# Two more source columns for SyncE and two destination columns for ScalarE in a gather-bound graph layer on one core

## The chip, the cores and the metric

The kernel runs on one core of one Trainium2 chip. The metric is the device time of one execution in microseconds (us), as the median of several runs.

## The reference

`x` has 100,000 nodes of 32 floats, and there are 25,000 edges with `src`, `dst` (sorted) and two heads of 32 edge attributes. The layer is:

```
h        = relu(layernorm(x))
en, ev   = (h @ W2s + b2s)[src], (h @ W2d + b2d)[dst]      # 2 heads x 32
e        = sum(leaky_relu(en + ev, 0.2) * attn, over 32)
alpha    = softmax of e over the edges of one dst          # per head
msg      = softmax(en * edge_attr * alpha, over 32)
g_sum    = sum of msg over the edges of one dst and over the heads
out      = x + (h + g_sum) @ W1 + b1
```

So each node's row is normalised, passed through W1 and written, and for each edge two rows of `x` have to be fetched, one by source and one by destination, and the destination's finished row has to be written again at a place that only the data tell.

## The kernel before

**Edges.** The 25,000 edges lie on 128 partitions by 196 columns (C). The first 64 columns (CA) are block 0, the other 132 block 1. GpSimd fetches one column of rows with one indirect DMA of 128 rows of 128 bytes (line 521), for sources and for destinations, into the tile `ends`, which holds all columns, so that no buffer has to come free. The last four source columns (`SINGLE`) it leaves out: SyncE fetches these row by row, reading four indices of a partition into registers (line 504) and issuing one DMA of 128 bytes for each (line 508), 512 in all. With the gathers done, GpSimd waits for the stores of all node chunks and then scatters the finished rows, a column a DMA (line 585, which is in `store_rows`): the 64 columns of block 0, one DMA of fixes, the 132 of block 1, with another of fixes in its last part.

**Groups.** The edges are worked in 13 groups: eleven of 16 columns, one of 12, one of 8. For each, VectorE sums (line 1070), centres, takes the variance (line 1075) behind ScalarE's square (line 695), and normalises; TensorE transposes and multiplies by the weights; ScalarE and VectorE move products out. The groups 4 to 11 also carry one of eight thirds of block 0 (the last pass: alpha, the second softmax, the run sums, the rows for the scatter, line 1239). The softmax of block 0 stands ahead of group 4. Behind group 12 come the softmax of block 1 and its eleven thirds of 12 columns.

**Nodes.** The 100,000 nodes are 125 partitions by 800 rows, in 13 chunks (M), twelve of 64 rows and one of 32, which share three buffers (`XB`). VectorE sums a chunk at line 1026 and adds the products at line 1045; ScalarE's ReLUs are at line 637 (`node_relu`). `MBEFORE`, 2, says how many chunks come ahead of the first group; group g then carries chunk MBEFORE + g.

**The order.** Each engine runs its instructions in the order written. SyncE loads the first three chunks and the edge attributes, and then for each chunk m waits until it is done, stores it (line 473), waits for that store, loads chunk m + 3 (line 471), and issues its part of the single rows. ScalarE's loop over the groups ends with the ReLUs of the node chunk:

```
for g, (c0, n) in enumerate(GROUPS):
    act.wait_ge(s_ecent, g + 1)                   # 694
    nc.scalar.activation(sqe ..., ACT.Square)     # 695
    ...
    if t is not None:
        third_rows(t)                             # 709
    ...
    if m < M:
        node_relu(m)                              # 713
```

VectorE's last group waits for the gathers of its columns and for all single rows (line 1069).

Of the kernel before, what the change touches and what calls it, by code (L numbers as in the profile page):

```python
# [5 lines left out]
def gnn_kernel(nc, x, src, dst, edge_attr, W1, b1, W2s, b2s, W2d, b2d, attn, out):  # L6
    fp32, bf16, i32 = mybir.dt.float32, mybir.dt.bfloat16, mybir.dt.int32
    ALU, ACT, AX = mybir.AluOpType, mybir.ActivationFunctionType, mybir.AxisListType
    ds = bass.ds

    N, F = x.shape
    E, H, _ = edge_attr.shape
# [9 lines left out]
    EP = 128  # L22
    C = -(-E // EP)
# [8 lines left out]
    EA = 112  # L32
    EARLY = 4

    SINGLE = 4
    SINGLE0 = C - SINGLE
    assert C % G == 0 and CA % G == 0 and 0 < LASTROW <= CB and EARLY <= G

    def block_cols(k):
# [16 lines left out]
    NG = len(GROUPS)  # L56
# [38 lines left out]
    M = len(CHUNKS)  # L95
    XB = 3
    assert N == PN * NN and NN == NU * U

    MBEFORE = 2
    assert M - MBEFORE <= NG - 2  # L100

    x_n = x.rearrange("(p n) f -> p n f", p=PN)
# [6 lines left out]
    with ctx:  # L109
        def sb(name, shape, dt=fp32):  # L110
            return ctx.enter_context(nc.sbuf_tensor(name, shape, dt))
# [4 lines left out]
        def sem(name):  # L116
            return ctx.enter_context(nc.semaphore(name))
# [23 lines left out]
        src_idx = sb("src_idx", [EP, C], i32)  # L141
        dst_idx = sb("dst_idx", [EP, C], i32)
# [11 lines left out]
        close = sb("close", [EP, C])  # L154
        cont_in = sb("cont_in", [EP, C])
        scat_idx = sb("scat_idx", [EP, C], i32)
        fix_f = sb("fix_f", [EP, 2])
        fix_idx = sb("fix_idx", [EP, 2], i32)
        whole = sb("whole", [EP, 4, F])
# [12 lines left out]
        ends = sb("ends", [EP, 2, C, F])  # L172
        base = ends[:, 1, :, :]
# [113 lines left out]

        src_sorted = nc.dram_tensor("src_sorted", [EP * C, 1], i32, kind="Internal").ap()
        dst_sorted = nc.dram_tensor("dst_sorted", [EP * C, 1], i32, kind="Internal").ap()
        attr_sorted = nc.dram_tensor("attr_sorted", [EP * C, HF], fp32, kind="Internal").ap()  # L290

        s_src = [sem(f"s_src{k}") for k in (0, 1)]
        s_dst = [sem(f"s_dst{k}") for k in (0, 1)]
# [11 lines left out]
        s_early = sem("s_early")  # L305
        s_sorted = sem("s_sorted")
        s_single = sem("s_single")
        s_again = sem("s_again")
        s_flag0 = sem("s_flag0")
        s_downs = sem("s_downs")  # L310
# [107 lines left out]
        def gathered(g):  # L418
            c0, n = GROUPS[g]
            early = EARLY if g == 0 else 0  # L420
            single = SINGLE if g == NG - 1 else 0
            return 16 * (2 * (n - early) - single)

        IDX_DMAS = (1, 3 + (PADS > 0))

# [23 lines left out]
        @block.sync  # L449
        def _(sp):  # L450
            load_indices(sp, 0, dst_idx, dst, s_dst)

            sp.wait_ge(s_pads, 1)
            one_row = lambda a, b: dst[a:b].rearrange("(p c) -> p c", p=1)
            sp.dma_start(dst_ext[0:1, 1:CA + 2], one_row(0, CA + 1)).then_inc(s_ext, 16)  # L455
            for k, p0, p1 in ((0, 1, EA + 1), (0, EA + 1, EP), (1, 0, EA), (1, EA, EP - 1)):
                n = COLS[k]
                sp.dma_start(dst_ext[p0:p1, EXT0[k]:EXT0[k] + n + 2],  # L458
                             bass.AP(tensor=dst.tensor, offset=dst.offset + EDGE0[k] + p0 * n - 1, ap=[[n, p1 - p0], [1, n + 2]])
                             ).then_inc(s_ext, 16)  # L460
            sp.dma_start(dst_ext[EP - 1:EP, EXT0[1]:EXT0[1] + LASTROW + 1], one_row(E - LASTROW - 1, E)).then_inc(s_ext, 16)
            sp.dma_start(border[:], dst[EDGE0[1] - 1:EDGE0[1]].rearrange("(a c) -> a c", a=1).to_broadcast([EP, 1])
                         ).then_inc(s_border, 16)

            def move(m, out_of_x):
                u, n = CHUNKS[m]
                for p0, p1 in ((0, PA), (PA, PN)):
                    here = xm[m % XB][p0:p1, 0:n * U, :]
                    there = slice(u * U, (u + n) * U)
                    if out_of_x:  # L470
                        sp.dma_start(here, x_n[p0:p1, there, :]).then_inc(s_load[m % XB], 16)
                    else:
                        sp.dma_start(out_n[p0:p1, there, :], here).then_inc(s_store[m % XB], 16)

            def load_attr(k):
                for p0, p1, n in rows_full(k):
                    e0 = EDGE0[k] + p0 * COLS[k]
                    sp.dma_start(er[p0:p1, COL0[k]:COL0[k] + n, :],
                                 r_e[e0:e0 + (p1 - p0 - 1) * COLS[k] + n, :].rearrange("(p c) j -> p c j", c=n)
                                 ).then_inc(s_attr[k], 16)  # L480
                if k == 1 and PADS:
                    sp.dma_start(er[EP - 1:EP, C - PADS:C, :], r_e[0:PADS, :].rearrange("(p c) j -> p c j", p=1)
                                 ).then_inc(s_attr[1], 16)


            sp.wait_ge(s_w, WEIGHT_DMAS)
            move(0, True)
            load_indices(sp, 1, dst_idx, dst, s_dst)
            load_attr(0)
            for m in range(1, XB):  # L490
                move(m, True)
            load_attr(1)
            for m in range(M):
                u, n = CHUNKS[m]
                sp.wait_ge(s_done, u + n)
                move(m, False)
                if m + XB < M:
                    sp.wait_ge(s_store[m % XB], 32 * (m // XB + 1))
                    move(m + XB, True)
                if m == 0:  # L500
                    sp.wait_ge(s_sorted, 1)
                    sp.wait_ge(s_src[1], 16 * IDX_DMAS[1])
                for p in range(EP * m // M, EP * (m + 1) // M):
                    _, edges = nc.values_load_multi_w_load_instructions(
                        src_idx[p:p + 1, SINGLE0:C], engines=[mybir.EngineType.SP], min_val=0, max_val=N - 1,
                        skip_runtime_bounds_check_because="src has nodes of x")
                    for j, v in enumerate(edges):
                        sp.dma_start(ends[p:p + 1, 0, SINGLE0 + j, :], x[ds(v, 1), :]).then_inc(s_single, 16)

        @block.gpsimd  # L510
        def _(pool):
# [4 lines left out]

            def gather(j, done):
                for side, idx in ((0, src_idx), (1, dst_idx)):
                    if side == 0 and j >= SINGLE0:
                        continue  # L520
                    nc.gpsimd.indirect_dma_start(  # L521
                        ends[:, side, j, :], None, x,
                        bass.IndirectOffsetOnAxis(ap=idx[:, j:j + 1], axis=0)).then_inc(done, 16)
# [78 lines left out]
        def _(act):  # L602
# [28 lines left out]
            def node_relu(m):  # L631
                u0, n = CHUNKS[m]
                for u in range(u0, u0 + n):
                    act.wait_ge(s_tm, u + 1)
                    if u > 1:
                        act.wait_ge(s_om, u - 1)
                    nc.scalar.activation(htm[u % 2][:], ps_tm[:, 0:4 * PN], ACT.Relu).then_inc(s_htm, 1)  # L637
# [9 lines left out]
            def edge_small(g, i):  # L647
# [4 lines left out]
                    act.wait_ge(s_leak, q)  # L652
                nc.scalar.activation(small_s[:, 0:n * HF], ps_s[0:EP, 0:n * HF], ACT.Copy, scale=SLOPE).then_inc(s_small, 1)  # L653

            for m in range(MBEFORE):
                node_square(m)
                node_sqrt(m)
                node_relu(m)

            def softmax_exp(k):  # L660
                for h in range(H):
# [29 lines left out]
            for g, (c0, n) in enumerate(GROUPS):  # L691
                m = MBEFORE + g
                t = third_with(g)
                act.wait_ge(s_ecent, g + 1)
                nc.scalar.activation(sqe[:, :, 0:n, :], xce[:, :, 0:n, :], ACT.Square).then_inc(s_esq, 1)
                act.wait_ge(s_evar, g + 1)
                nc.scalar.activation(stde[:, 0:2 * n], vare[:, 0:2 * n], ACT.Sqrt, scale=1.0 / F, bias=eps[0:EP, :]).then_inc(s_estd, 1)
                if m < M:
                    node_square(m)
                if t is not None:  # L700
                    third_exp(t)
                for i in range(len(UNITS[g])):
                    edge_relu(g, i)
                if m < M:
                    node_sqrt(m)
                for i in range(len(UNITS[g])):
                    edge_small(g, i)
                if t is not None:
                    third_rows(t)
                if g == GA - 1:  # L710
                    softmax_exp(0)
                if m < M:
                    node_relu(m)

            softmax_exp(1)
            act.wait_ge(s_between, 2)
# [161 lines left out]
        def _(dve):  # L878
# [176 lines left out]
            def edge_norm(g):  # L1055
# [11 lines left out]
                dve.wait_ge(s_gather[g], gathered(g))  # L1067
                if g == NG - 1:
                    dve.wait_ge(s_single, 16 * EP * SINGLE)
                V.reduce_sum(by_side(sume), a, AX.X).then_inc(s_esum, 1)  # L1070
                dve.wait_ge(s_esum, t)
                V.scalar_tensor_tensor(ac, every(sume), -1.0 / F, a, ALU.mult, ALU.add).then_inc(s_ecent, 1)
# [275 lines left out]
```

## Time and profile before

| | |
|---|---|
| median of 3 runs | 749.14 us (748.39 to 749.42) |
| profiled execution, time | 749.23 us |
| profiled execution, span | 747.6 us |
| GpSimd busy | 562.0 us, 75% |
| VectorE busy | 487.7 us, 65% |
| TensorE busy | 313.8 us, 42% |
| ScalarE busy | 183.5 us, 25% |

The span runs from the first to the last instruction of the profiled execution; the time also holds what lies around them. Busy time is that of the engines' own work. Instructions that load registers or issue DMAs on SyncE and ScalarE do not count as busy, though nothing else can start on that engine meanwhile.

### The profile page before, as it was taken

The numbers are of one execution on the slowest core, as the hardware profiler recorded it, in microseconds if no ns is written. First come the engines' busy times: TensorE is split into PE (matmuls) and PEld (weight loads), VectorE is DVE, ScalarE is ACT, GpSimd is POOL, SyncE is SP. The second block draws the span as 40 slices with busy tenths as digits, with TensorE's granted clock in tenths as the row PEclk, the third lists the DMA queues.
The fourth block names the chain that finished last, engine by engine and source line by source line (L and its number), as shares of the span: only waits on it lengthen the run. The fifth ranks groups of instructions, "written<-read, shape, count | busy, mean of one in ns | idle before, by whom it ended". The sixth has DMA issues, their size and how long they took to land.

```text
span 747.6 us, 7698 instructions
## 1 busy us (share of the span) xinstructions
PE 313.8 (42%) x1873; PEld 251.4 (34%) x1873; DVE 487.7 (65%) x751; ACT 183.5 (25%) x278; POOL 562.0 (75%) x592
## 2 busy tenths in 40 slices
PE   0055558565446464745547374554213122217100
PEld 0054346454234453544436263442101111117000
DVE  4854887867685969596876777865776656662000
ACT  0312223212142333323242424312212222220000
POOL 6777777777777777777777777777777777677777
PEclk9995698695668878686969697866555555555555
DMA  1897234134131323222131212100000000000000
GB/s 36 257 258 157 69 70 124 39 99 123 14 104 34 83 55 82 57 69 69 26 84 14 69 14 69 42 10 8 8 9 9 12 12 11 10 12 13 12 12 10
DMA packets 27331, 42.33 MB, mean 57 GB/s; under 512 B 14326, under 2 KB 23779, under 8 KB 24029
## 3 DMA queue, kind: packets, MB, share of 16 engines
q1 hardware_dynamic: 6104, 32.30, 15.1%
q0 software_dynamic: 18752, 9.00, 7.9%
q10 hardware_dynamic: 2430, 0.54, 0.3%
q8 instruction: 15, 0.25, 0.1%
q14 instruction: 30, 0.25, 0.1%
HBM read 26.39 MB, written 16.04 MB: 57 GB/s over the span
## 4 chain that ended last, share of the span: by engine, by line
POOL 73%; issue 25%; POOLq 1%; DMA 0%; SPq 0%; DVE 0%; PE 0%
POOL ends L521 48%; POOL out_dram L585 25%; POOLq L585 1%; DMA dst_ext<-in_dst_dram 0%; SPq L458 0%; POOLq L533 0%; DVE cont L898 0%; SPq L430 0%; DVE downs L900 0%; SPq L455 0%; PE ps_te L729 0%; DVE unsorted L902 0%; POOLq L534 0%; POOLq L596 0%; POOLq L582 0%
## 5 line engine op out<-in xcount | busy, mean ns | idle before, releaser
L585 POOL DMA_INDIRECT out_dram<-ends,scat_idx x196 | 191.1, 975 | 62.4 <-issue 62.1
L521 POOL DMA_INDIRECT ends<-in_x_dram,dst_idx x196 | 186.6, 952 | 59.7 <-issue 59.7
L521 POOL DMA_INDIRECT ends<-in_x_dram,src_idx x192 | 181.7, 946 | 60.4 <-issue 57.9
L775 PE MATMUL ps_te<-ident,xce 128*128 128x128 f32 x98 | 27.5, 435 | 139.4 <-DVE xce L1080 122.6
L754 PE MATMUL ps_om<-w_blocks,htm 128*125 128x128 f32 x400 | 73.3, 310 | 0.0
L775 PEld LDWEIGHTS ps_te<-ident,xce 128*128 128x128 f32 x98 | 17.5, 217 | 146.6 <-DVE xce L1080 125.0
L754 PEld LDWEIGHTS ps_om<-w_blocks,htm 128*125 128x125 f32 x400 | 62.6, 198 | 0.0
L800 PE MATMUL ps_te<-ident,ends 128*128 128x128 f32 x49 | 15.7, 394 | 96.2 <-ACT ends L683 91.6
L741 PE MATMUL ps_tm<-ident,xcm 125*128 125x125 f32 x200 | 34.3, 299 | 46.1 <-DVE xcm L1037 35.2
L1045 DVE TENSOR_TENSOR xm<-ps_om,xm 125x512 f32<-125x512 f32 x50 | 32.6, 684 | 22.7 <-PE ps_om L754 22.7
L637 ACT ACTIVATE htm<-ps_tm 128x500 f32<-128x500 f32 x50 | 29.4, 588 | 70.4 <-PE ps_tm L741 70.4
L753 PE MATMUL ps_om<-bias_parts,ones 128*125 128x128 bf16 x200 | 45.3, 227 | 1.8 <-DVE xm L1045 1.8
L1088 DVE TENSOR_TENSOR leak<-ps_s,small_s 128x512 f32<-128x512 f32 (+1 forms) x25 | 16.8, 674 | 42.4 <-ACT small_s L653 42.3
L842 PE MATMUL ps_s<-w2s_blocks,hte 128*128 128x256 f32 x98 | 44.1, 546 | 0.0
L741 PEld LDWEIGHTS ps_tm<-ident,xcm 125*128 125x128 f32 x200 | 25.4, 155 | 50.3 <-issue 22.8
L842 PE MATMUL ps_s<-w2d_blocks,hte 128*128 128x256 f32 x98 | 41.7, 518 | 0.0
L800 PEld LDWEIGHTS ps_te<-ident,ends 128*128 128x128 f32 x49 | 7.3, 190 | 100.8 <-ACT ends L683 94.6
L653 ACT ACTIVATE small_s<-ps_s 128x512 f32<-128x512 f32 (+1 forms) x25 | 14.7, 589 | 100.7 <-PE ps_s L842 100.7
L1032 DVE TENSOR_REDUCE varm<-sqm 125x64 f32<-125x2048 f32 (+1 forms) x13 | 28.6, 2203 | 8.5 <-ACT sqm L624 8.5
L807 PE MATMUL ps_b<-w_blocks,ut 128*128 128x128 f32 x98 | 27.5, 414 | 13.3 <-ACT ut L689 13.3
L624 ACT ACTIVATE sqm<-xcm 125x2048 f32<-125x2048 f32 (+1 forms) x13 | 24.0, 1844 | 34.6 <-DVE xcm L1029 34.6
L1239 DVE TENSOR_TENSOR ends<-ps_b,ends 128x256 f32<-128x256 f32 (+1 forms) x30 | 11.2, 374 | 32.0 <-PE ps_b L807 32.0
(199 smaller groups left out, 824.1 us busy)
## 6 DMA issues: line engine op xcount, KB each, us to landing
xm<-in_x_dram SPq DMA_DIRECT2D x12, 896.0 KB
out_dram<-xm SPq DMA_DIRECT2D x12, 896.0 KB
ends<-in_x_dram SPq DMA_DIRECT2D x512, 0.1 KB
er<-in_edge_attr_2x_dram SPq DMA_DIRECT2D x1, 3696.0 KB
ends<-in_x_dram,dst_idx POOLq DMA_INDIRECT x196, 2.5
out_dram<-ends,scat_idx POOLq DMA_INDIRECT x196, 2.1
ends<-in_x_dram,src_idx POOLq DMA_INDIRECT x192, 2.5
er<-in_edge_attr_2x_dram SPq DMA_DIRECT2D x1, 2048.0 KB, 10.4
```

Of the source, the lines that this page charges most:

```text
L521: nc.gpsimd.indirect_dma_start(ends[:, side, j, :], None, x, bass.IndirectOffsetOnAxis(ap=idx[:, j:j + 1], axis=0)).then_inc(done, 16)
L585: nc.gpsimd.indirect_dma_start(out, bass.IndirectOffsetOnAxis(ap=idx, axis=0), of, None, bounds_check=N - 1, oob_is_err=False).then_inc(s_ ...
L624: nc.scalar.activation(sqm[:, 0:n, :], xcm[:, 0:n, :], ACT.Square).then_inc(s_msq, 1)
L637: nc.scalar.activation(htm[u % 2][:], ps_tm[:, 0:4 * PN], ACT.Relu).then_inc(s_htm, 1)
L741: t = nc.tensor.transpose(ps_tm[:, g * PN:(g + 1) * PN], flat(xcm[:, a:a + G, :]), ident[0:PN, 0:PN])
L753: nc.tensor.matmul(o, ones[:, 0:PN], biased("b1"), start=True, stop=False)
L754: mm = nc.tensor.matmul(o, htm[u % 2][:, g * PN:(g + 1) * PN], w1_blocks[:], start=False, stop=True)
L775: t = nc.tensor.transpose(ps_te[:, o * EP:(o + 1) * EP], flat(xce[:, side, c + a * G:c + (a + 1) * G, :]), ident[0:EP, 0:EP])
L807: mm = nc.tensor.matmul(ps_b[0:EP, a * G * F:(a + 1) * G * F], ut[:, a * EP:(a + 1) * EP], w1_blocks[:], start=True, stop=True)
L842: mm = nc.tensor.matmul(o, rows_t[a], w[:], start=False, stop=f == len(factors) - 1)
L1032: V.reduce_sum(varm[:, 0:n], sq, AX.X).then_inc(s_mvar, 1)
L1045: V.tensor_tensor(o, ps_om[u % 2][0:PN, :], o, ALU.add).then_inc(s_done, 1)
```

## The change

`SINGLE` becomes 6, so two more source columns are SyncE's (768 rows). A new `SINGLE_DST` of 2 gives the last two destination columns to ScalarE (256 rows). The lists of the nodes for both go through DRAM into partition 0, so that one read brings 24 values (four edges' six) to SyncE, or 16 (eight edges' two) to ScalarE. SyncE writes and reads these lists ahead of its loop, fetches one of 14 shares there, and another behind each chunk. ScalarE fetches one or two batches of 16 rows at the end of its part of each group but the last. `MBEFORE` becomes 4. GpSimd leaves out the four columns.

```diff
-    SINGLE = 4
+    SINGLE = 6
     SINGLE0 = C - SINGLE
+    AT_ONCE = 4
+
+    SINGLE_DST = 2
+    SINGLE_DST0 = C - SINGLE_DST
+    DST_AT_ONCE = 8
...
-    MBEFORE = 2
+    MBEFORE = 4
...
             load_attr(1)
+
+            sp.wait_ge(s_sorted, 1)
+            sp.wait_ge(s_dst[1], 16 * IDX_DMAS[1])
+            sp.dma_start(dst_single.rearrange("(p c) w -> p (c w)", c=SINGLE_DST), dst_idx[:, SINGLE_DST0:C]).then_inc(s_single_dst_idx, 16)
+            sp.wait_ge(s_single_dst_idx, 16)
+            sp.dma_start(single_dst_idx[0:1, 0:EP * SINGLE_DST], dst_single.rearrange("(a p) w -> a (p w)", a=1)
+                         ).then_inc(s_single_dst_idx, 16)
+            sp.wait_ge(s_src[1], 16 * IDX_DMAS[1])
+            sp.dma_start(src_single.rearrange("(p c) w -> p (c w)", c=SINGLE), src_idx[:, SINGLE0:C]).then_inc(s_single_idx, 16)
+            sp.wait_ge(s_single_idx, 16)
+            sp.dma_start(single_idx[0:1, 0:EP * SINGLE], src_single.rearrange("(a p) w -> a (p w)", a=1)).then_inc(s_single_idx, 16)
+            sp.wait_ge(s_single_idx, 32)
+
+            def fetch_rows(share):
+                for q in range(EP // AT_ONCE * share // (M + 1), EP // AT_ONCE * (share + 1) // (M + 1)):
+                    n = AT_ONCE * SINGLE
+                    _, nodes = nc.values_load_multi_w_load_instructions(
+                        single_idx[0:1, q * n:(q + 1) * n], engines=[mybir.EngineType.SP], min_val=0, max_val=N - 1,
...
+                    for i, v in enumerate(nodes):
+                        p, j = q * AT_ONCE + i // SINGLE, SINGLE0 + i % SINGLE
+                        sp.dma_start(ends[p:p + 1, 0, j, :], x[ds(v, 1), :]).then_inc(s_single, 16)
+
+            fetch_rows(0)
             for m in range(M):
...
                     move(m + XB, True)
-                if m == 0:
-                    sp.wait_ge(s_sorted, 1)
-                    sp.wait_ge(s_src[1], 16 * IDX_DMAS[1])
-                for p in range(EP * m // M, EP * (m + 1) // M):
...
+                fetch_rows(m + 1)
...
-                    if side == 0 and j >= SINGLE0:
+                    if j >= (SINGLE0, SINGLE_DST0)[side]:
                         continue
...
+            def fetch_rows(g):
+                parts = EP // DST_AT_ONCE
+                for q in range(parts * g // (NG - 1), parts * (g + 1) // (NG - 1)):
+                    n = DST_AT_ONCE * SINGLE_DST
+                    _, nodes = nc.values_load_multi_w_load_instructions(
+                        single_dst_idx[0:1, q * n:(q + 1) * n], engines=[mybir.EngineType.Activation], min_val=0, max_val=N - 1,
...
+                    for i, v in enumerate(nodes):
+                        p, j = q * DST_AT_ONCE + i // SINGLE_DST, SINGLE_DST0 + i % SINGLE_DST
+                        act.dma_start(base[p:p + 1, j, :], x[ds(v, 1), :]).then_inc(s_single_dst, 16)
...
                 node_relu(m)
+            act.wait_ge(s_single_dst_idx, 32)
...
                 if m < M:
                     node_relu(m)
+                if g < NG - 1:
+                    fetch_rows(g)
...
                     dve.wait_ge(s_single, 16 * EP * SINGLE)
+                    dve.wait_ge(s_single_dst, 16 * EP * SINGLE_DST)
```

## Rows read from the trace of the kernel before

In these rows PE is TensorE, PEld its weight loads, DVE VectorE, ACT ScalarE, POOL GpSimd and SP SyncE; a q behind the name is the engine's instruction queue.

**Rows 1.** The page: the span, busy time by engine, the chain that ended last.

```profile
span 747.6 us, 7698 instructions
PE 313.8 (42%) x1873; PEld 251.4 (34%) x1873; DVE 487.7 (65%) x751; ACT 183.5 (25%) x278; POOL 562.0 (75%) x592
...
POOL 73%; issue 25%; POOLq 1%; DMA 0%; SPq 0%; DVE 0%; PE 0%
```

**Rows 2.** Timeline of GpSimd: start, duration (us), operation, idle time before.

```profile
486.12 0.94 POOL L521 DMA_INDIRECT ends<-in_x_dram,dst_idx  x1 [0.30 <-issue]
487.37 0.94 POOL L521 DMA_INDIRECT ends<-in_x_dram,dst_idx  x1 [0.30 <-issue]
...
490.31 1.01 POOL L585 DMA_INDIRECT out_dram<-ends,scat_idx  x1 [0.30 <-issue]
...
573.88 0.97 POOL L585 DMA_INDIRECT out_dram<-ends,scat_idx  x1 [0.30 <-issue]
```

**Rows 3.** Line 1070, a group's first instruction: ns min/median/max, starts; waits in us, times.

```profile
L1070 DVE TENSOR_REDUCE ps_few<-ends x13: 694/1218/1229, 73.0 to 505.1; 128x32 f32<-128x1024 f32 x11, 128x24 f32<-128x768 f32 x1, 128x16 f32<-128x512 f32 x1
...
  DMA ends<-in_x_dram,dst_idx: 8.5, 3
  DMA ends<-in_x_dram: 2.2, 1
```

**Rows 4.** Timeline of VectorE: the first rows of block 1.

```profile
540.35 0.42 DVE L1239 TENSOR_TENSOR ends<-ps_b,ends 128x256 f32<-128x256 f32 x1 [1.97 <-PE ps_b L807]
```

**Rows 5.** Timeline of VectorE: where node chunks 0 and 1 begin.

```profile
28.78 2.29 DVE L1026 TENSOR_REDUCE ps_few<-xm 125x64 f32<-125x2048 f32 x1
...
52.36 2.28 DVE L1026 TENSOR_REDUCE ps_few<-xm 125x64 f32<-125x2048 f32 x1
```

**Rows 6.** Timeline of SyncE's queue: loads (L471), stores (L473), single rows (L508).

```profile
21.17 0.76 SPq L471 DMA_DIRECT2D xm<-in_x_dram  x2
...
67.06 0.76 SPq L471 DMA_DIRECT2D xm<-in_x_dram  x2
...
95.55 22.45 SPq L508 DMA_DIRECT2D ends<-in_x_dram  x40
118.05 0.77 SPq L473 DMA_DIRECT2D out_dram<-xm  x2
123.16 0.77 SPq L471 DMA_DIRECT2D xm<-in_x_dram  x2
```

**Rows 7.** Stretches: us, busy time by engine, granted clock, DMA share, GB/s.

```profile
28.00:52.50 24.50, 9.94 (x64) 9.39 (x64) 13.22 (x13) 5.89 (x7) 18.52 (x20) 1.00 1.05 284
407.60:446.30 38.70, 18.48 (x103) 14.91 (x103) 30.30 (x39) 12.30 (x18) 29.26 (x32) 0.78 0.19 40
446.30:479.10 32.80, 19.10 (x112) 15.35 (x110) 25.68 (x40) 11.06 (x17) 24.88 (x27) 0.84 0.20 45
```

**Rows 8.** DMA issues: size, and us from issue to landing.

```profile
dst_idx<-in_dst_dram SPq DMA_DIRECT2D x1, 32.0 KB, 1.9
```

**Rows 9.** Lines 504 and 508, SyncE's single rows: ns min/median/max, starts.

```profile
L504 SPq TENSOR_LOAD <-src_idx x128: 548/563/1460, 67.9 to 501.8; - x128
...
L508 SPq DMA_DIRECT2D ends<-in_x_dram x512: 224/225/938, 68.7 to 503.8; - x171
```

**Rows 10.** Timeline of ScalarE and VectorE from group 6 to group 7.

```profile
325.46 0.59 ACT L637 ACTIVATE htm<-ps_tm 128x500 f32<-128x500 f32 x1 [1.15 <-PE ps_tm L741]
328.32 1.06 ACT L695 ACTIVATE sqe<-xce 128x1024 f32<-128x1024 f32 x1 [2.28 <-DVE xce L1072]
...
333.00 1.21 DVE L1075 TENSOR_REDUCE vare<-sqe 128x32 f32<-128x1024 f32 x1
```

**Rows 11.** Timeline of ScalarE's queue: its own DMAs at the start.

```profile
0.88 0.40 ACTq L430 DMA_DIRECT2D src_idx<-in_src_dram  x1
...
5.26 0.53 ACTq L611 DMA_DIRECT2D attn_all<-in_L_gnn_attn_dram  x1
...
8.23 1.49 ACTq L433 DMA_DIRECT2D src_idx<-in_src_dram  x1
```

More of the change, by code:

```diff
@@ L156, in gnn_kernel @@
         scat_idx = sb("scat_idx", [EP, C], i32)
+        single_idx = sb("single_idx", [1, EP * SINGLE], i32)
+        single_dst_idx = sb("single_dst_idx", [1, EP * SINGLE_DST], i32)
         fix_f = sb("fix_f", [EP, 2])
@@ L289, in gnn_kernel @@
         dst_sorted = nc.dram_tensor("dst_sorted", [EP * C, 1], i32, kind="Internal").ap()
+        dst_single = nc.dram_tensor("dst_single", [EP * SINGLE_DST, 1], i32, kind="Internal").ap()
+        src_single = nc.dram_tensor("src_single", [EP * SINGLE, 1], i32, kind="Internal").ap()
         attr_sorted = nc.dram_tensor("attr_sorted", [EP * C, HF], fp32, kind="Internal").ap()
@@ L307, in gnn_kernel @@
         s_single = sem("s_single")
+        s_single_idx = sem("s_single_idx")
+        s_single_dst = sem("s_single_dst")
+        s_single_dst_idx = sem("s_single_dst_idx")
         s_again = sem("s_again")
@@ L421, in gathered @@
             single = SINGLE if g == NG - 1 else 0
-            return 16 * (2 * (n - early) - single)
+            single_dst = SINGLE_DST if g == NG - 1 else 0
+            return 16 * (2 * (n - early) - single - single_dst)
         IDX_DMAS = (1, 3 + (PADS > 0))
@@ L492, in _ @@
             load_attr(1)
+            sp.wait_ge(s_sorted, 1)
[14 more added lines that the diff above has]
+                        single_idx[0:1, q * n:(q + 1) * n], engines=[mybir.EngineType.SP], min_val=0, max_val=N - 1,
+                        skip_runtime_bounds_check_because="src has nodes of x")
+                    for i, v in enumerate(nodes):
+                        p, j = q * AT_ONCE + i // SINGLE, SINGLE0 + i % SINGLE
+                        sp.dma_start(ends[p:p + 1, 0, j, :], x[ds(v, 1), :]).then_inc(s_single, 16)
+            fetch_rows(0)
             for m in range(M):
@@ L499, in _ @@
                     move(m + XB, True)
-                if m == 0:
-                    sp.wait_ge(s_sorted, 1)
-                    sp.wait_ge(s_src[1], 16 * IDX_DMAS[1])
-                for p in range(EP * m // M, EP * (m + 1) // M):
[L504 to L508, printed above, removed]
+                fetch_rows(m + 1)
         @block.gpsimd
@@ L653, in edge_small @@
                 nc.scalar.activation(small_s[:, 0:n * HF], ps_s[0:EP, 0:n * HF], ACT.Copy, scale=SLOPE).then_inc(s_small, 1)
+            def fetch_rows(g):
[4 more added lines that the diff above has]
+                        single_dst_idx[0:1, q * n:(q + 1) * n], engines=[mybir.EngineType.Activation], min_val=0, max_val=N - 1,
+                        skip_runtime_bounds_check_because="dst has nodes of x")
+                    for i, v in enumerate(nodes):
+                        p, j = q * DST_AT_ONCE + i // SINGLE_DST, SINGLE_DST0 + i % SINGLE_DST
+                        act.dma_start(base[p:p + 1, j, :], x[ds(v, 1), :]).then_inc(s_single_dst, 16)
             for m in range(MBEFORE):
```

## The prediction

> **What bounds the kernel now.** I read the page of the profile first: GpSimd is busy 562.0 of 747.6 us, and the chain that ended last is 73% GpSimd and 25% "issue", with nothing else on it [rows 1]. The timeline of GpSimd says what that "issue" is: each gather takes 0.94 us and the next starts 1.25 us after it started, with 0.30 us between, right up to the last gather, and of the scatters behind them 65 start in the 83.6 us from 490.31 to 573.88, 1.29 us each [rows 2]. So GpSimd never waits for data, and each indirect DMA that leaves it is worth 1.25 us as long as the others keep up.
>
> How far do the others lag? VectorE starts its 13 groups at 73.0 to 505.1 us, and in all of it waited three times for a gather, 8.5 us, and once, 2.2 us, for SyncE's single rows [rows 3]. So VectorE's own chain fills some 421 of those 432 us (432.1 - 8.5 - 2.2): it is a second bound beside GpSimd. What saves it is the order of the scatters: GpSimd first writes 64 columns and a fix of the first block (490.31 to 573.88 us), and only then needs rows of the second block, whose first are there at 540.77 us (540.35 + 0.42) [rows 2, 4]. The reserve is 573.88 - 540.77 = 33 us. From the start of the last group (505.1) to those rows it takes 35.7 us.
>
> The time is the profiled execution's, 749.23 us, for a span of 747.6, so 1.6 us lie around it; the median of the runs is 749.14, the same.
>
> **Part 1, GpSimd.** Two source columns and two destination columns leave it: 4 x 1.25 = **5.0 us** less. Its first scatter could start at 485.3 and it would ask for the second block's rows at 568.9.
>
> **Part 2, the start (MBEFORE 4, and SyncE's rows ahead of its first store).** VectorE begins chunk 0 at 28.78 and chunk 1 at 52.36: 23.6 us a chunk; the first group starts 20.6 us behind the last of them [rows 3, 5]. Four chunks make 28.8 + 3 x 23.6 + 20.6 = 120 us. But chunk 3 reuses the buffer of chunk 0, so it needs the store of chunk 0 and then its own load, and both now stand behind new work on SyncE. That is: two small DMAs to DRAM and two back, waited for. The loads ahead of them in the queue are 9.5 MB by their shapes (three chunks of 1.02 and 6.4 of edge attributes), which at 284 GB/s from 21.2 us are through at about 55 us, and certainly by 67 us, when the store of chunk 0, issued behind them, had landed [rows 6, 7]. I take 60, and 2 us for each of the three hops behind it, as the 32 KB of destinations landed 1.9 us after their issue [rows 8]: SyncE is free at 66 us. Its 48 rows of share 0: one issues 40 rows in 22.45 us with 9 register loads of 0.65 between them (0.563 and gaps), so a row is 0.415 us [rows 6, 9]. A load of 24 values instead of 4 is not in the trace: 0.65 us if it costs what a load of four does, 3.9 if each four cost one load; I take 1.4, nearer the lower end, which is the row's own. Two batches of 24 are 2 x (10.0 + 1.4) = 23 us (21 to 28). The store goes at 89, its landing takes 5.1 us (118.05 to 123.16), the load of chunk 3 is there at about 100. So the first group starts at 120 to 128; I take **123**, 50 us later than before. Chunk 4's load is then a few us late for group 0 as well, +6 over the first groups (0 to 25).
>
> **Part 3, the groups.** Two node chunks fewer lie in them. A group with a whole chunk takes 38.7 us, one with half a chunk 32.8 [rows 7]: a chunk is 11.8 us, two are 23.6. The chain is 421 - 24 = 397 us, and as VectorE is now behind the gathers no wait for them is left. Without ScalarE's fetches the last group would start at 123 + 6 + 397 = 526, its rows be there at 562, 7 us ahead of need. The reserve of 33 is thus spent before ScalarE issues a row.
>
> **Part 4, ScalarE's fetches.** 256 rows in 16 batches of 16; over 12 hand-overs eight have one batch and four have two. They stand at the end of ScalarE's work of a group and ahead of its square of the next, in order. What is queued behind: the square, on which VectorE's variance waits, and the whole group behind that. The hand-over from group 6 to 7: ScalarE's last ReLU ends at 326.05, the square takes 1.06 us, and VectorE comes to the variance at 333.00 [rows 10]. **The slack is 333.00 - 326.05 - 1.06 = 5.9 us**; I use it for all twelve. A row: around the DMA stand 0.19 us of register work (0.415 - 0.225, the DMA's own median on SyncE [rows 9]). The DMA itself on ScalarE isn't shown for such rows. From below it is SyncE's 0.225; from above the 0.53 of ScalarE's own DMAs (0.40 the first of them); one of one row took even 1.49, behind eight others [rows 11]. I take 0.36, the middle: 0.55 us a row (0.41 to 0.74). A load of 16 values: 0.65 to 2.6 us, taken as 1.1. One batch is 16 x 0.55 + 1.1 = 9.9 us (7.2 to 14.4), two are 19.8. The delay is what is over the slack: 8 x (9.9 - 5.9) + 4 x (19.8 - 5.9) = **88 us** (44 to 160). The two new waits cost nothing: ScalarE's for its list of indices is met at 66 us, long before its first group, and VectorE's for the destinations' rows ends some 2 us behind the last batch, while the square behind that batch is late anyway. SyncE's 32 batches are 365 us of issuing, with 13 stores and 10 landings between them some 430, so its rows are done well before 614. Nothing later takes the delay back: behind the square the group's order is fixed, and the other idle time of VectorE sits behind the same chain.
>
> **The sum.** Last group at 526 + 88 = 614, first rows of the second block at 650. GpSimd, ready at 568.9, stands 81 us. From the first of those scatters to the end of the span it took 747.6 - 573.88 = 173.7 us [rows 1, 2]. 650 + 0.3 + 173.7 + 1.6 = **826 us**. With the lower ends of ScalarE's costs it is 781; with the upper ones 526 + 160 = 686, which makes 897, and 920 if SyncE's loads are at their upper end too.
>
> A rule of the Trainium skill speaks against this change harder than the rows do. The trace has 0.563 us for a load of four registers [rows 9], 0.14 each. The page "Runtime: NRT & Kernel Launch", section "Instruction fetch mechanics", has such loads at some 200 ns per register, bulk or not; an estimate by that page makes a load of 16 3.2 us and the time about 860.
>
> **The rivals.**
> Register loads cost by the register. Worked from the row, 0.14 us each: 24 are 3.4 us, 16 are 2.3. A batch of ScalarE is 11.1, delays are 16 x 11.1 - 12 x 5.9 = 107 us, and SyncE's shares grow by 4 to 6 us each, which makes chunks 4 to 6 late by some 12 more: 857 us. For it: nothing between four and sixteen is shown. Against: the same. The Trainium skill's rule above goes this way.
> ScalarE issues as fast as SyncE, 0.41 us a row with a cheap load: 44 us of delay, 781 us. For it: its first DMA took 0.40, less than its others; against: even that is above SyncE's 0.225 [rows 9, 11].
> **The other side: the hand-over hides the fetches.** Its place is that same slack. The delays must stay under the 7 us of reserve, so 16 x batch - 71 < 7, a batch under 4.9 us, a row under 0.27 us. Then GpSimd never stops: 749.2 - 5.0 = 744 us. Against: the register work and SyncE's own DMA are already 0.415. For: the slack could be larger than I read at one hand-over, or VectorE's start earlier.
> The delays come near 12 us and eat just the gain: 749.
>
> **Chances.** The forecast's mechanism at about 0.55 us a row (790 to 850) has 0.58; dear loads or dear DMAs (850 to 900) 0.2; a cheap ScalarE (755 to 790) 0.13; hidden 0.07; no change 0.02. A measurement of this kernel can tell 0.2%, 1.5 us, from no change. 80% range: 778 to 880, which takes in the mechanism's range, most of the dear and some of the cheap case. Faster 0.07, same 0.02, slower 0.91.
>
> **What would show it.** VectorE's first group at about 123 us (load of chunk 3 landing near 100); one or two batches of row DMAs on ScalarE between its last ReLU and its square, each some 10 us, with VectorE idle ahead of its variance by 4 us and by 14; groups of 43 and more us with no wait for a gather at all; the last group at about 614; a stop of GpSimd ahead of its scatters, as it now waits for the stores of the last chunk too, and again ahead of the second block. It is wrong if ScalarE's square starts on time, or if GpSimd's scatters still begin at 485 and run through. If the last group starts near 614 but the parts differ, the terms and not the mechanism are off.

## The result, and the profile after

The changed kernel takes 801.17 us (median of 4 runs, 800.20 to 802.04) against 748.80 for the kernel before in the same measurement: a ratio of 1.070 (95% interval 1.069 to 1.071). It is 52 us slower. The forecast was slower, 826 us, in a range of 778 to 880.

The page of the changed kernel: busy time by engine, the chain that ended last, and one group of instructions (busy us, mean ns, idle time before it and what ended it).

```profile
span 799.0 us, 9157 instructions
...
PE 314.4 (39%) x1873; PEld 253.3 (32%) x1873; DVE 490.2 (61%) x751; ACT 183.7 (23%) x278; POOL 557.3 (70%) x588
...
POOL 7%; DVE 7%; issue 3%; PE 3%; ACT 3%; POOLq 0%
...
L1120 DVE TENSOR_REDUCE vare<-sqe 128x32 f32<-128x1024 f32 (+2 forms) x13 | 15.0, 1156 | 40.5 <-ACT sqe L737 40.4
```

Against [rows 1], the busy times are the same within 3 us, but for GpSimd's four DMAs, in 51 us more of span; the row DMAs that SyncE and ScalarE have in addition do not count as busy. TensorE's granted clock over the span is 0.677 for 0.698 before, and its busy time 314.4 us for 313.8, so the loss does not lie there. The chain that ended last no longer is GpSimd all the way: the part of it that the page follows, 23% of the span, runs through VectorE, TensorE and ScalarE too. GpSimd's timeline shows where its time went.

```profile
482.93 0.95 POOL L551 DMA_INDIRECT ends<-in_x_dram,dst_idx  x1 [0.30 <-issue]
497.95 1.01 POOL L615 DMA_INDIRECT out_dram<-ends,scat_idx  x1 [14.07 <-DMA out_dram<-xm]
...
576.46 0.97 POOL L615 DMA_INDIRECT out_dram<-ends,scat_idx  x1 [6.52 <-DVE ends L1284]
...
625.44 0.97 POOL L615 DMA_INDIRECT out_dram<-ends,scat_idx  x1 [37.81 <-DVE ends L1284]
```

It gathers as before and is done at 483.9 us, where [rows 2] has the first scatter start at 490.31. Then it stops three times: for the store of the last node chunk, for the last rows of block 0, and for the first of block 1. Each stop less the usual 0.30 us: 13.8 + 6.2 + 37.5 = 57.5 us. **748.8 - 5.0 + 57.5 = 801.3 us**, which is the result.

All three stops are VectorE's lateness. Its groups, line 1115 for [rows 3]'s line 1070, start at

```profile
L1115 DVE TENSOR_REDUCE ps_few<-ends x13: 695/1217/1219, 127.0 to 588.1; 128x32 f32<-128x1024 f32 x11, 128x24 f32<-128x768 f32 x1, 128x16 f32<-128x512 f32 x1
```

and these are its new waits (engine, line, by whom: us in total, times, the longest):

```profile
DVE vare L1120 <- ACT sqe L737: 40.4, 9, 9.8
DVE ps_few L1070 <- DMA xm<-in_x_dram: 25.1, 5, 11.6
DVE ps_few L1115 <- DMA ends<-in_x_dram: 9.8, 1, 9.8
```

The first is ScalarE's square, late behind the row DMAs. The second is node chunks that SyncE loaded late (6.45 us of it ahead of the first group). The third is the wait for ScalarE's rows ahead of the last group; their last DMA is issued at 586.7. Waits for gathers are gone: VectorE is behind them throughout.

The hand-over from group 6 to 7, the place of [rows 10], on ScalarE:

```profile
415.22 0.59 ACT L667 ACTIVATE htm<-ps_tm 128x500 f32<-128x500 f32 x1 [1.15 <-PE ps_tm L785]
416.57 6.31 ACTq L694 DMA_DIRECT2D ends<-in_x_dram  x16
422.92 1.06 ACT L737 ACTIVATE sqe<-xce 128x1024 f32<-128x1024 f32 x1 [7.12 <-issue]
```

Sixteen rows and their register load stand where ScalarE had waited 2.28 us. The square starts 7.5 us behind VectorE's start of the group (415.40) instead of 2.5, and VectorE waits 1.4 us for it; with two batches it waits 9 to 10. The hand-overs to groups 10 and 11 cost nothing, as the slack there is larger; the one to group 8 costs 5.3 with a single batch (last section). On SyncE's queue, the start:

```profile
28.14 0.35 SPq L510 DMA_DIRECT2D dst_single<-dst_idx  x1
66.31 0.22 SPq L512 DMA_DIRECT2D single_dst_idx<-dst_single  x1
...
72.44 21.76 SPq L528 DMA_DIRECT2D ends<-in_x_dram  x48
94.26 0.77 SPq L487 DMA_DIRECT2D out_dram<-xm  x2
99.38 0.77 SPq L485 DMA_DIRECT2D xm<-in_x_dram  x2
```

The first small DMA waits 38 us for its landing, the loads being ahead of it. The first store goes at 94.26, the load of chunk 3 at 99.38.

### The profile page after: what moved, and what is told of

Same layout as the page of the kernel before. It is cut to its first block and busy times, and to the rows that moved or that the text cites. A ratio compares the mean times of both kernels' runs of the same rounds, so it can differ in the third digit from the quotient of the medians.

```text
span 799.0 us, 9157 instructions
## 1 busy us (share of the span) xinstructions
PE 314.4 (39%) x1873; PEld 253.3 (32%) x1873; DVE 490.2 (61%) x751; ACT 183.7 (23%) x278; POOL 557.3 (70%) x588
## 5 line engine op out<-in xcount | busy, mean ns | idle before, releaser
L551 POOL DMA_INDIRECT ends<-in_x_dram,dst_idx x194 | 183.5, 946 | 59.2 <-issue 59.2
L551 POOL DMA_INDIRECT ends<-in_x_dram,src_idx x190 | 179.9, 947 | 59.7 <-issue 57.6
L798 PE MATMUL ps_om<-w_blocks,htm 128*125 128x128 f32 x400 | 76.7, 319 | 0.0
L785 PE MATMUL ps_tm<-ident,xcm 125*128 125x125 f32 x200 | 36.8, 315 | 79.0 <-DVE xcm L1081 68.1
L798 PEld LDWEIGHTS ps_om<-w_blocks,htm 128*125 128x125 f32 x400 | 65.5, 206 | 0.0
L1089 DVE TENSOR_TENSOR xm<-ps_om,xm 125x512 f32<-125x512 f32 x50 | 33.0, 685 | 40.7 <-PE ps_om L798 40.7
L1070 DVE TENSOR_REDUCE ps_few<-xm 125x64 f32<-125x2048 f32 (+1 forms) x13 | 28.7, 2207 | 25.1 <-DMA xm<-in_x_dram 25.1
L1133 DVE TENSOR_TENSOR leak<-ps_s,small_s 128x512 f32<-128x512 f32 (+1 forms) x25 | 16.9, 675 | 43.4 <-ACT small_s L683 43.2
L737 ACT ACTIVATE sqe<-xce 128x1024 f32<-128x1024 f32 (+2 forms) x13 | 13.1, 1007 | 129.5 <-issue 94.4
L886 PE MATMUL ps_s<-w2s_blocks,hte 128*128 128x256 f32 x98 | 41.5, 517 | 0.0
L1120 DVE TENSOR_REDUCE vare<-sqe 128x32 f32<-128x1024 f32 (+2 forms) x13 | 15.0, 1156 | 40.5 <-ACT sqe L737 40.4
L886 PE MATMUL ps_s<-w2d_blocks,hte 128*128 128x256 f32 x98 | 39.4, 494 | 0.0
```

The lines of the kernel that those rows point to most:

```text
L551: nc.gpsimd.indirect_dma_start(ends[:, side, j, :], None, x, bass.IndirectOffsetOnAxis(ap=idx[:, j:j + 1], axis=0)).then_inc(done, 16)
L785: t = nc.tensor.transpose(ps_tm[:, g * PN:(g + 1) * PN], flat(xcm[:, a:a + G, :]), ident[0:PN, 0:PN])
L798: mm = nc.tensor.matmul(o, htm[u % 2][:, g * PN:(g + 1) * PN], w1_blocks[:], start=False, stop=True)
L886: mm = nc.tensor.matmul(o, rows_t[a], w[:], start=False, stop=f == len(factors) - 1)
L1070: V.reduce_sum(summ[:, 0:n], a, AX.X).then_inc(s_msum, 1)
L1089: V.tensor_tensor(o, ps_om[u % 2][0:PN, :], o, ALU.add).then_inc(s_done, 1)
```

## The experiments

A measure that serves for all of them is the stretch from VectorE's first group to its last (from the row of the groups' first instruction); it holds the groups' own work and every delay in them.

**1. Without ScalarE's rows.**

```diff
-                    if j >= (SINGLE0, SINGLE_DST0)[side]:
+                    if side == 0 and j >= SINGLE0:
...
-                if g < NG - 1:
-                    fetch_rows(g)
...
-                    dve.wait_ge(s_single_dst, 16 * EP * SINGLE_DST)
```

> The changed kernel without ScalarE's rows: GpSimd gathers all 196 destination columns again, everything else stays (six source columns on SyncE, MBEFORE 4, the lists through DRAM). My theory: ScalarE's fetches cost the 40.4 us that VectorE waits for the square and the 9.8 us ahead of its last group. Without them the last group starts at 588 - 50 = 538 us, or some us later where VectorE then meets SyncE's loads earlier; the first rows of block 1 are there at 574 to 580, GpSimd asks for them at 571.4: 750 to 757 us. Rival, the start alone is the cause (four chunks ahead, SyncE's rows ahead of its first store): the time stays within 10 us of 801.

Measured: 754.11 us, ratio 1.008 (1.006 to 1.010). The groups' starts and GpSimd's only stop ahead of a block:

```profile
L1111 DVE TENSOR_REDUCE ps_few<-ends x13: 682/1218/1221, 125.5 to 538.7; 128x32 f32<-128x1024 f32 x11, 128x24 f32<-128x768 f32 x1, 128x16 f32<-128x512 f32 x1
```

```profile
576.39 0.97 POOL L614 DMA_INDIRECT out_dram<-ends,scat_idx  x1 [5.45 <-DVE ends L1280]
```

The stretch is 413.2 us here and 461.1 in the changed kernel: ScalarE's rows are worth 48 us of it. What is left, 754 instead of 746, is the start and SyncE's late loads.

**2. ScalarE's rows alone**, in the kernel before: `SINGLE` 4, `MBEFORE` 2, SyncE's loop as it was.

> The kernel before with ScalarE's rows alone: two destination columns on ScalarE at the end of its groups, SINGLE 4, MBEFORE 2, SyncE's rows as before (the destinations' list goes through DRAM behind the load of chunk 3). My theory: the same waits for the square come back, about 40 us, but the reserve of 33 us is there to meet them and the waits for gathers (8.5 us) go: the first group starts at 73 to 76 us, the last at 535 to 545, block 1's rows are there at 571 to 581, GpSimd asks at 571.4: 747 to 757 us. Rival, the hand-over delay alone makes the loss of 52 us: near 790 or more.

Measured: 787.40 us, ratio 1.052 (1.046 to 1.058). The expectation missed by 30 us, and so did the reason. VectorE's groups start at 74.7 to 558.5 us, the last 14 later than I had allowed (it waits 52.0 us for the square, not 40). Block 1 caused no stop all the same, because GpSimd had lost 40 us before it. The whole loss is that one stop, at another place:

```profile
485.60 0.94 POOL L541 DMA_INDIRECT ends<-in_x_dram,dst_idx  x1 [0.30 <-issue]
526.64 1.01 POOL L605 DMA_INDIRECT out_dram<-ends,scat_idx  x1 [40.09 <-DMA out_dram<-xm]
```

With `MBEFORE` 2 the last node chunk lies in group 10, and GpSimd may not scatter before that chunk is stored. There are thus two deadlines: the last chunk's store at some 485 us, block 1's rows at 569.

**3. The change with MBEFORE 2.**

```diff
-    MBEFORE = 4
+    MBEFORE = 2
```

> The changed kernel with MBEFORE 2 in place of 4, nothing else. My theory: VectorE's first group starts at 73 us and not 127, and two more chunks (23.6 us) lie in the groups; the net is 30 us earlier, less some 5 to 10 for chunks that SyncE now loads late: the last group starts at 560 to 570 and the time is 770 to 780 us. Rival, the number of chunks ahead does not matter because the sum of the work is the same: 795 to 805. Rival, SyncE's late loads become the bound of the early groups and take all of it back: 795 or more.

Measured: 786.81 us, ratio 1.050 (1.048 to 1.052); over my 770 to 780, under the rivals' 795. The last group starts at 563.7, as expected; the stop of 44.4 us is again that for the last chunk's store. So `MBEFORE` 4 costs 24 us at the one deadline and wins 30 at the other; in sum the change with `MBEFORE` 2 is 14 us faster (786.8 for 801.2).

**4. ScalarE's batches at another place**, between its two copies of `ps_s`.

```diff
                 for i in range(len(UNITS[g])):
                     edge_small(g, i)
+                    if i == 0 and g < NG - 1:
+                        fetch_rows(g)
...
-                if g < NG - 1:
-                    fetch_rows(g)
```

> The changed kernel with ScalarE's batches at another place in the same group: between its two copies of ps_s (before L653), where it waited 8.8 us for TensorE in the group I read, instead of at the end. A batch is 7.2 us, so eight groups of one batch hide it and four of two are late by some 5 us each: the 50 us of waits become about 20, and the time is 765 to 780 us. Rival, any place on ScalarE costs the same because the chain has no room: near 800.

Measured: 814.93 us, ratio 1.088 (1.086 to 1.090): worse, where I had expected better. The stretch grows from 461.1 to 477.1 us. VectorE's wait for the copy, 43.2 us in all in the changed kernel, is

```profile
L1133 DVE TENSOR_TENSOR leak<-ps_s,small_s 128x512 f32<-128x512 f32 (+1 forms) x25 | 16.9, 675 | 113.8 <-ACT small_s L683 113.8
```

I had read the 8.8 us of ScalarE's waiting in one group and taken them for all. They exist in groups 4 to 8, which carry both a third and a node chunk: there groups 4, 6 and 7 with one batch take 40.0, 38.9 and 39.9 us, as without rows (38.5, 39.8, 38.8 in experiment 1). In groups 0 to 3 and 9 to 11 the same place has less, and a single batch costs 3 to 6 us. A double one costs 12 to 14 in groups 5, 8 and 11, and 4 in group 2, where VectorE waits for a node chunk in experiment 1. Not every place costs the same, so the rival falls too: what counts is the slack of that place in that group.

**5. SyncE's first store and load ahead of its new work.**

```diff
-            sp.wait_ge(s_sorted, 1)
...
-            fetch_rows(0)
             for m in range(M):
...
+                if m == 0:
+                    sp.wait_ge(s_sorted, 1)
...
-                fetch_rows(m + 1)
+                fetch_rows(m)
```

> The changed kernel with one thing moved on SyncE: the store of chunk 0 and the load of chunk 3 go first, the lists and the first share of rows behind them (13 shares instead of 14). My theory: SyncE's lateness costs VectorE 7 us at the first group's start (127 against 120) and the 18 to 25 us it waits for chunk loads; both go. The last group starts near 563 and not 588, block 1's rows are there at 599, the wait for the last store goes, and the time is 770 to 778 us. Rival, the lateness is covered by the waits for ScalarE that follow: 795 or more.

Measured: 779.13 us, ratio 1.041 (1.038 to 1.044), 1 us over the range. The groups start at 121.0 to 565.0, the wait for chunk loads falls from 25.1 to 2.5 us, that for the square stays at 40.7. Put right alone, SyncE's order takes 22 us off the 801; ScalarE's rows taken out alone take 47 off (experiment 1). The two do not add up to the loss of 52, because the reserve of 33 us meets a part of either once the other is gone.

**6. Both mended.** SyncE as in 5, and ScalarE's rows in 32 batches of 8, where it waits anyway.

```diff
-    DST_AT_ONCE = 8
+    DST_AT_ONCE = 4
+    PRE = 1
+    AT_SQUARE = (1,) * 9 + (0,) * 3
+    BETWEEN = (0,) * 4 + (2,) * 4 + (1,) + (0,) * 3
+    AT_END = (1,) * 12
...
```

(batches behind the ReLUs of chunks 2 and 3; between square and root; between the two copies of `ps_s`; at the group's end)

> The same SyncE order as in e5_sp_order, and ScalarE's rows in 32 batches of 8, one at a time where ScalarE waits anyway: behind the ReLUs of chunks 2 and 3, between the square and the root in groups 0 to 8, between the two copies of ps_s in groups 4 to 8 (two in 4 to 7, one in 8), and one at each group's end. A batch is 8 x 0.376 + 0.78 = 3.8 us, under the 5.9 us of slack at the end and the 4.9 and 8.8 us of waiting at the two other places. My theory: no delay or under 15 us in all, the last group starts at 520 to 533, GpSimd never stops and the four columns are worth 5 us: 743 to 746 us. Rival, ScalarE has no room in the chain anywhere: every us of its 100 us of rows comes back and the time stays over 770.

Measured: **744.67 us, ratio 0.9932 (0.9918 to 0.9945)**, 0.7% faster than the kernel before. The same hand-over, from group 6 to 7:

```profile
377.24 3.19 ACTq L698 DMA_DIRECT2D ends<-in_x_dram  x8
380.48 1.06 ACT L745 ACTIVATE sqe<-xce 128x1024 f32<-128x1024 f32 x1 [3.53 <-issue]
381.44 3.17 ACTq L698 DMA_DIRECT2D ends<-in_x_dram  x8
384.88 0.32 ACT L749 ACTIVATE stde<-vare,eps 128x32 f32<-128x32 f32 x1 [3.34 <-DVE vare L1133]
```

Both batches fit: ScalarE still waits for VectorE ahead of the root. The stretch is 402.5 us, the last group starts at 524.9, and all that is left of the stops is 1.0 us for the last store.

**7. MBEFORE 4 alone**, in the kernel before.

> The kernel before with MBEFORE 4 alone. My theory: the first group starts at 120 us instead of 73 and the last at 518 to 525 instead of 505, the reserve of 33 us takes it, GpSimd does not stop: 748 to 751 us. Rival, the four chunks ahead are themselves a part of the loss: over 755.

Measured: 749.83 us, ratio 1.000 (0.999 to 1.001). The groups start at

```profile
L1070 DVE TENSOR_REDUCE ps_few<-ends x13: 684/1218/1219, 121.3 to 516.8; 128x32 f32<-128x1024 f32 x11, 128x24 f32<-128x768 f32 x1, 128x16 f32<-128x512 f32 x1
```

The last group is 12 us later than in [rows 3], the reserve takes it, and the undisturbed stretch is 395.5 us.

**8. ScalarE's rows spread, SyncE's order as the change has it.**

> The changed kernel with ScalarE's rows spread as in e6_act_spread, but SyncE's order as the change has it. My theory: the waits for the square (40 us) and ahead of the last group (10 us) go nearly all, SyncE's late loads stay: like the kernel without ScalarE's rows (754 us) less two columns, 748 to 760 us. Rival: as in e4_act_middle, near 800.

Measured: 754.70 us, ratio 1.006 (1.005 to 1.008). The last group starts at 544.5 us. With the rows spread, SyncE's order is worth 10 us (754.7 for 744.7).

**9. Experiment 2 with MBEFORE 4.**

> e2_act_rows_alone with MBEFORE 4 in place of 2. My theory of why e2 missed: GpSimd's stop there is not ahead of block 1 but ahead of its first scatter, 40 us, waiting for the store of the last node chunk, which sits in group 10 with MBEFORE 2 and in group 8 with 4. So here that stop goes to under 5 us, and one of 25 to 35 us ahead of block 1 takes its place, since the first group starts at 121 and the last near 563: 770 to 782 us. Rival, the stop in e2 has another cause than the place of the last chunk (slow stores, or the queue full of rows): it stays near 40 us, and the time is 785 or more.

Measured: 793.67 us, ratio 1.060 (1.059 to 1.062). GpSimd at the two deadlines, and between them ahead of the last rows of block 0:

```profile
487.77 1.01 POOL L605 DMA_INDIRECT out_dram<-ends,scat_idx  x1 [0.66 <-issue]
...
567.21 0.97 POOL L605 DMA_INDIRECT out_dram<-ends,scat_idx  x1 [8.00 <-DVE ends L1274]
...
616.53 0.97 POOL L605 DMA_INDIRECT out_dram<-ends,scat_idx  x1 [38.14 <-DVE ends L1274]
```

The stop for the store goes, as the place of the last chunk says, and the two others take its place. The cause of the miss in 2 is settled. The size missed by 12 us: the last group starts at 578.8, not 563. VectorE waits 54.1 us for the square here, 40.7 in experiment 5; most batches are dearer (last section), and in group 2 it waits 4.4 us where it waits for a node chunk in experiment 5.

**10. One destination column more on ScalarE**, on top of experiment 6.

```diff
-    SINGLE_DST = 2
+    SINGLE_DST = 3
```

> e6_act_spread with one more destination column on ScalarE (SINGLE_DST 3): the same 32 places, 12 rows in each, 12 x 0.376 + 0.98 = 5.5 us a batch. GpSimd has 1.25 us less, asks for block 1's rows at 567.6, and in e6 they were there at 561.8, so 5.8 us of reserve are left. My theory: a batch of 5.5 is under the 5.9 at the end of a group, but over the 4.9 at the square, and two of them over the 8.8 between the copies, by 10 us or so in all: a stop of 0 to 8 us ahead of block 1, 743 to 751 us. Rival, ScalarE still has room: 743.4. Rival, the room is used up already: over 752.

Measured: 779.18 us, ratio 1.044 (1.040 to 1.048). The second rival holds, 28 us above my range: GpSimd stops 10.9 us for the last store and 24.8 ahead of block 1. VectorE waits 57.8 us for the copies (48.7 in experiment 6) and for the root

```profile
  ACT stde L749: 22.5, 13
```

where it waited 3.2 in experiment 6. It also waits 9.8 us more for the products of the node chunks and 2.8 more for the square; the stretch is 443.8 us against 402.5. Each place was over its slack by one or two us, and I had added up only some of the places.

| | first group | last group | stretch | median us |
|---|---|---|---|---|
| before | 73.0 | 505.1 | 432.1 | 748.8 |
| 7 MBEFORE 4 alone | 121.3 | 516.8 | 395.5 | 749.8 |
| 6 both mended | 122.4 | 524.9 | 402.5 | 744.7 |
| 1 no rows on ScalarE | 125.5 | 538.7 | 413.2 | 754.1 |
| 8 rows spread | 125.2 | 544.5 | 419.3 | 754.7 |
| 5 SyncE's order | 121.0 | 565.0 | 444.0 | 779.1 |
| the change | 127.0 | 588.1 | 461.1 | 801.2 |

The starts are those of the profiled executions. In experiment 1 that one took 751.7 us and in experiment 8 757.9, so the 6 us between the stretches of these two rows are no finding.

## Why the prediction was right, and where it was not

**What bounds.** GpSimd at 1.25 us a gather, VectorE's chain behind it with a reserve of 33 us: shown. GpSimd gathers 5 us less (Part 1), and once the last group starts by 525 us the gain arrives (experiment 6), while in experiment 1 a start at 538.7 costs more than the columns gain.

**The start (Part 2).** Forecast 123 us for the first group, measured 127.0. SyncE's first small DMA was free of the loads at 66.31, not at 60, and the first registers are loaded at 70.7, not at 66; a row and its register work took what I had taken, and the load of 24 values 1.68 us for my 1.4. The step that was too small is the one behind it, "+6 over the first groups": the stretch without ScalarE's rows is 17.7 us longer in experiment 1 than in experiment 7 (413.2 for 395.5). In the changed kernel VectorE waited 18.7 us there (25.1 less the 6.45 ahead of the first group), 11.6 of it for one chunk, behind the share of 72 rows. My range for it was 0 to 25.

**The groups (Part 3).** Forecast 397 us for the stretch without delays, measured 395.5 in experiment 7. That the reserve is spent before ScalarE issues a row is shown by experiment 1: 754 us.

**ScalarE's fetches (Part 4).** The mechanism, rows in order ahead of the square with 5.9 us of slack, is what the trace of after shows and what experiments 1, 4 and 6 confirm from three sides. The term was mis-sized. ScalarE's register loads and row DMAs (ns min/median/max), and its square behind two batches:

```profile
L689 ACTq TENSOR_LOAD <-single_dst_idx x16: 1187/1198/1301, 160.8 to 578.9; - x16
...
L694 ACTq DMA_DIRECT2D ends<-in_x_dram x256: 231/232/1415, 162.2 to 586.7; - x128
```

```profile
382.94 1.06 ACT L737 ACTIVATE sqe<-xce 128x1024 f32<-128x1024 f32 x1 [15.14 <-issue]
```

A row DMA took a median of 0.232 us, not 0.36, and a row from start to start 0.387, not 0.55. From ScalarE's last ReLU to its square one batch took 7.1 us (415.81 to 422.92), not 9.9, and two took 15.1, not 19.8; the first register load begins beside that ReLU, which hides 0.6 of its 1.2 us. By the prediction's own formula that is 8 x (7.1 - 5.9) + 4 x (15.1 - 5.9) = 46 us; measured 48 (461.1 - 413.2), forecast 88. I took the middle between SyncE's DMAs and ScalarE's large ones, when a DMA of one row should have been priced by the row of a DMA of one row.

**The sum.** For the last group's start: 614 forecast, + 4 (start) + 12 (chunk loads) - 1.5 (groups) - 40 (ScalarE) = 588.5; measured 588.1. The parts are differences between the same stretches, so the sum proves nothing of its own. It shows that two errors of opposite sign leave the forecast 25 us high: that it is not 40 is luck.

**The rivals.** Register loads by the register was wrong: 4, 8, 16 and 24 values took 0.563, 0.724, 1.198 and 1.679 us, 0.04 to 0.06 us for each further one on a base of 0.2 to 0.4. An estimate by the 200 ns per register of the Trainium skill ("Runtime: NRT & Kernel Launch", "Instruction fetch mechanics") is 4.8 us for 24 of them; the trace has 1.68, and the measurement decides. "ScalarE issues as fast as SyncE" had the right price, and 781 us for it missed the chunk loads. The hand-over that hides the fetches was false for this change. Experiment 6, with batches of 3.8 us, shows that the slack can hide nearly all of them; the rival's bound of 4.9 us was for 16 batches at the groups' ends, and no run has that.

**Left open.** I named the wait for the last chunk's store as a sign, but gave it no place in the sum, and my expectations for experiments 2 and 3 fell for that. In the changed kernel it costs nothing of its own, since block 1's stop comes later and would only be longer without it; this is argued from the trace and was not run.

## What to carry to other kernels

A list of small instructions put "between" two stages of an in-order engine is put ahead of the next stage: price one batch against the slack at that very place, in every group in which it stands, and cut it into pieces that fit. The same four columns gave 801 us in batches of 16 at the group's end and 745 us in batches of 8 over several places, with the store that frees a buffer ahead of the new work. And when a reserve is used up, look for all the deadlines that it stood for: here one was block 1's rows, the other the last store.

## What the runs showed of the hardware that I had not expected

A DMA of one 128-byte row costs ScalarE's queue a median of 0.232 us, as SyncE's 0.225, though two of ScalarE's at the start took 0.40 and 0.53 [rows 11]. But where SyncE issues the store of a whole chunk (1 MB) meanwhile, ScalarE's rows are slower: in the changed kernel that happens twice, and each time three rows in the 4 us behind the store took 0.7 to 1.4 us. ScalarE's batch and SyncE's store beside it:

```profile
192.89 9.09 ACTq L694 DMA_DIRECT2D ends<-in_x_dram  x16
```

```profile
194.60 0.84 SPq L487 DMA_DIRECT2D out_dram<-xm  x2
```

The batch took 9.09 us instead of 6.31. A chunk's load beside a batch, at 330.10, did much less (6.55 us), and SyncE's own rows show the same behind a store: two of the 512 in the kernel before, 2.3 us behind one, took 0.93 us. In experiments 2 and 9 SyncE's stores fall into most of ScalarE's batches, and in experiment 9 the waits for the square are 1 to 2 us longer than in experiment 5 in most groups (2.9 us in group 4 for 1.4): a second engine's small DMAs were not independent of the first one's large ones. What in the hardware joins them, no run here shows.
